# A graph layer with layer norm: the first four adjacency slabs masked by ScalarE signs, eight PSUM banks, and two groups finished straight from PSUM

## What was changed

- Slabs 0 to 3 are no longer compared with zero by VectorE in 4096 float32 elements. ScalarE takes the sign of the slab into an 8-bit float (`signs`, in the memory of `hilo`), and VectorE keeps one bit of each byte, working on 1024 words of 32 bits. The buffer of such a slab is free when the sign is made; slabs 4 to 7 are loaded on that. These four signs, masks and transposes stand inside the hidden stage, at pairs 6 to 14; their degree counts come after it.
- The aggregate has eight PSUM banks in place of four; the hidden stage's PSUM tiles lie in banks 4 to 7.
- x is loaded in four chunks in place of three, the maxima of x are taken earlier, and the scale and the splits come one pair earlier.
- ScalarE's loads run up to 12 slabs ahead of its copies in place of 8.
- The last eight tiles in place of the last four are read by VectorE straight from PSUM; the loops of the tail are unrolled.

```diff
@@ -24,12 +10,14 @@
 MARK = 4
 STAGE = 4
 RING = 8
-BANKS = 4
-X_CHUNKS = (1, 3, 4)
-TURN, SPREAD, SPLIT = 7, 8, 9
-
-MASK_AT, TURN_AT = 7, 8
-LOAD_AT = (1, 3, 5, 7)
+BANKS = 8
+X_CHUNKS = (1, 1, 2, 4)
+TURN, SPREAD, SPLIT = 6, 7, 8
+
+EARLY = (7, 9, 11, 13)
+MAX_AT = ((0, 1), (2,), (3,), (), (4, 5), (6, 7))
+LOAD_AT = (0, 1, 2, 3)
+LEAD = 12
 EPS = 1e-5
 WARM_UP = 8
 
@@ -46,7 +34,7 @@
     KC = F // P
     PAIRS = T // 2
     X_FROM = [sum(X_CHUNKS[:c]) for c in range(len(X_CHUNKS) + 1)]
-    PRELOAD = RING
+    DIRECT = T - BANKS
     assert T % RING == 0 and RING % STAGE == 0 and RING % BANKS == 0 and F == 256 and T * MARK < 256
     assert QC == GROUPS * QP * WORD and STAGE == WORD
 
@@ -73,8 +61,8 @@
 
 
         agg = ctx.enter_context(nc.psum_tensor("agg", [P, BANKS, 2 * F], F32))
-        xT_ps = ctx.enter_context(nc.psum_tensor("xT_ps", [P, 2, 2 * KC, P], F32))
-        h_ps = ctx.enter_context(nc.psum_tensor("h_ps", [P, 2, 2, F], F32))
+        xT_ps = agg[:, 4:6].rearrange("p k (j n) -> p k j n", j=2 * KC)
+        h_ps = agg[:, 6:8].rearrange("p k (j f) -> p k j f", j=2)
 
 
         x_sb = sb("x_sb", [P, T, F], F32)
@@ -105,6 +93,7 @@
         xT_sb = early[:, 1024:2048].rearrange("p (k j n) -> p k j n", k=2, j=2 * KC)
         part_max, all_max, both_max = col[:, 0:2], col[:, 2:4], col[:, 4:6]
         b_max, lead, scale, unscale, eps, warm = (col[:, i:i + 1] for i in range(6, 12))
+        signs = hilo[:].rearrange("p k f -> p (k f)").bitcast(F8).rearrange("p (r c) -> p r c", r=QUADS)
         max_rows, max_cols = agg[0:1, 2, 0:2 * P].rearrange("p (k n) -> p k n", k=2), agg[:, 3, 0:2]
 
 
@@ -118,6 +107,7 @@
         max_step, max_turned, max_spread = sem("max_step"), sem("max_turned"), sem("max_spread")
         scale_ready = sem("scale_ready")
         hi_ready, lo_ready = sem("hi_ready"), sem("lo_ready")
+        sign_made = sem("sign_made")
         mask_made, maskT_ready, deg_added = sem("mask_made"), sem("maskT_ready"), sem("deg_added")
         agg_full, agg_copied, g_ready = sem("agg_full"), sem("agg_copied"), sem("g_ready")
         deg_step = sem("deg_step")
@@ -160,7 +150,10 @@
                 load_x(sp, c, (0, 1))
             for e in range(STAGE):
                 load_adj(sp, 0, e, (0, 1))
-            with sp.Fori(1, GROUPS) as m:
+            for e in range(WORD):
+                sp.wait_ge(sign_made, e + 1)
+                load_adj(sp, 1, e, (0, 1))
+            with sp.Fori(2, GROUPS) as m:
                 for e in range(WORD):
                     sp.wait_ge(mask_made, WORD * m + (e - STAGE + 1))
                     load_adj(sp, m, e, (0, 1))
@@ -181,7 +174,7 @@
             nc.gpsimd.affine_select(out=ident, in_=ident, compare_op=ALU.not_equal, fill=1.0, base=0,
                                     pattern=[[-1, P]], channel_multiplier=1).then_inc(ident_ready, 1)
 
-            with pool.Fori(0, (T - WORD) // 2) as i:
+            with pool.Fori(0, DIRECT // 2) as i:
                 for j in range(2):
                     pool.wait_ge(agg_copied, 2 * i + (j + 1))
                     nc.gpsimd.tensor_tensor(g_sb[:, bass.ds(2 * i + j, 1), :], hilo[:, j:j + 1, 0:F], hilo[:, j:j + 1, F:2 * F],
@@ -191,7 +184,8 @@
         def _(act):
             load_x(act, 0, (2, 3))
             act.dma_start(b_sb, b.rearrange("(a f) -> a f", a=1).broadcast_to([P, F])).then_inc(w_landed, 16)
-            load_x(act, 1, (2, 3))
+            for c in range(1, len(X_CHUNKS)):
+                load_x(act, c, (2, 3))
             act.wait_ge(zeros_ready, 1)
             nc.scalar.copy(warm, eps)
 
@@ -201,31 +195,53 @@
                 nc.scalar.activation(parts[:, 2 * u:2 * u + 2, 0:F], g_sb[:, 2 * u:2 * u + 2, :],
                                      ACT.Copy, scale=scale).then_inc(hi_ready, 1)
 
+
+            def load_slab(t):
+
+                act.wait_ge(mask_made, t - STAGE + 1)
+                load_adj(act, t // WORD, t % WORD, (2, 3))
+
+            def sign_slab(t):
+
+                act.wait_ge(adj_landed[t], 16 * QUADS)
+                if t >= 1:
+                    act.wait_ge(mask_made, t)
+                nc.scalar.activation(signs, adj_f[:, t], ACT.Sign, saturate=False).then_inc(sign_made, 1)
 
             for u in range(PAIRS):
                 act.wait_ge(xT_ready, u + 1)
                 if u >= 2:
                     act.wait_ge(h_ready, u - 1)
                 nc.scalar.copy(xT_sb[:, u % 2], xT_ps[:, u % 2]).then_inc(xT_copied, 1)
-                if u + 2 < len(X_CHUNKS):
-                    load_x(act, u + 2, (2, 3))
                 if u in LOAD_AT:
                     load_adj(act, 0, LOAD_AT.index(u), (2, 3))
                 if u == SPLIT + 1:
                     act.wait_ge(scale_ready, 1)
                 for k in split_after[max(u - 1, 0)]:
                     split_hi(k)
+                if u + 1 in EARLY:
+                    sign_slab(EARLY.index(u + 1))
+                if u in EARLY:
+                    act.wait_ge(sign_made, EARLY.index(u) + 1)
+                    load_adj(act, 1, EARLY.index(u), (2, 3))
             for k in split_after[PAIRS - 1] + split_after[PAIRS]:
                 split_hi(k)
-            for t in range(STAGE, PRELOAD):
-                act.wait_ge(mask_made, t - STAGE + 1)
-                load_adj(act, t // WORD, t % WORD, (2, 3))
-
-            def copy_aggregate(t, k):
+            def copy_aggregate(t):
 
                 act.wait_ge(agg_full, t + 1)
-                act.wait_ge(g_ready, t - 1)
-                nc.scalar.copy(hilo[:, k % 2], agg[:, k]).then_inc(agg_copied, 1)
+                if t >= 2:
+                    act.wait_ge(g_ready, t - 1)
+                nc.scalar.copy(hilo[:, t % 2], agg[:, t % BANKS]).then_inc(agg_copied, 1)
+
+            for t in range(STAGE + len(EARLY), RING):
+                load_slab(t)
+            loaded = RING
+            for t in range(DIRECT):
+                copy_aggregate(t)
+                for _ in range(2):
+                    if loaded < min(t + 1 + LEAD, T):
+                        load_slab(loaded)
+                        loaded += 1
 
             def normalise(m):
 
@@ -241,29 +257,10 @@
                 nc.scalar.activation(std[:, m % 2, tiles], mv[:, m % 2, tiles, 1], ACT.Sqrt,
                                      bias=eps).then_inc(std_ready, 1)
 
-            for t in range(BANKS):
-                act.wait_ge(agg_full, t + 1)
-                if t >= 2:
-                    act.wait_ge(g_ready, t - 1)
-                nc.scalar.copy(hilo[:, t % 2], agg[:, t]).then_inc(agg_copied, 1)
-                act.wait_ge(mask_made, t + PRELOAD - STAGE + 1)
-                load_adj(act, (t + PRELOAD) // WORD, t % WORD, (2, 3))
-            with act.Fori(1, GROUPS - PRELOAD // WORD) as m:
-                for e in range(WORD):
-                    copy_aggregate(WORD * m + e, e)
-                    act.wait_ge(mask_made, WORD * m + (e + PRELOAD - STAGE + 1))
-                    load_adj(act, m + PRELOAD // WORD, e, (2, 3))
-
-
-            copies = list(range(T - PRELOAD, T - WORD))
-            for t in copies[:2]:
-                copy_aggregate(t, t % BANKS)
             for m in range(GROUPS - 1):
                 root(m)
                 if m >= 1:
                     normalise(m - 1)
-                if m + 2 < len(copies):
-                    copy_aggregate(copies[m + 2], copies[m + 2] % BANKS)
             normalise(GROUPS - 2)
 
             root(GROUPS - 1, slice(0, WORD - 1))
@@ -287,6 +284,15 @@
                     dve.wait_ge(maskT_ready, t)
                 nc.vector.tensor_scalar(mask8[:], adj_f[:, r % STAGE], 0.0, float(MARK), ALU.not_equal,
                                         ALU.mult).then_inc(mask_made, 1)
+
+            def mark_signs(t):
+
+
+                dve.wait_ge(sign_made, t + 1)
+                if t >= 1:
+                    dve.wait_ge(maskT_ready, t)
+                nc.vector.tensor_scalar(mask8[:].bitcast(U32), signs.bitcast(U32), MARK * 0x01010101, None,
+                                        ALU.bitwise_and).then_inc(mask_made, 1)
 
             def turn_mask(t, r, first):
 
@@ -335,11 +341,10 @@
             nc.vector.tensor_reduce(part_max[:, 1:2], w_sb, AX.XY, ALU.max,
                                     apply_absolute_value=True).then_inc(max_step, 1)
             nc.vector.tensor_reduce(b_max, b_sb, AX.X, ALU.max, apply_absolute_value=True).then_inc(max_step, 1)
-            max_x(0)
             for u in range(PAIRS):
+                for m in MAX_AT[u] if u < len(MAX_AT) else ():
+                    max_x(m)
                 hidden_pair(u)
-                if u < GROUPS - 1:
-                    max_x(u + 1)
                 if u == TURN - 1:
                     dve.wait_ge(x_maxed, GROUPS)
                     nc.vector.tensor_reduce(part_max[:, 0:1], x_max[:], AX.X, ALU.max).then_inc(max_step, 1)
@@ -367,17 +372,15 @@
                     dve.wait_ge(scale_ready, 1)
                 for k in split_after[u]:
```

(48 more changed lines are left out.)

## The computation

```python
def _layernorm(x, axis=-1, eps=1e-05):
    m = jnp.mean(x, axis=axis, keepdims=True)
    v = jnp.var(x, axis=axis, keepdims=True)
    return (x - m) / jnp.sqrt(v + eps)

# x: 4096 x 256, adj: 4096 x 4096, both float32; adj holds only 0.0 and 1.0
A = (adj != 0).astype(x.dtype)
hidden = x @ W + b                    # W: 256 x 256
deg = jnp.sum(A, axis=0)
x = _layernorm(x + A @ hidden / deg[:, None], axis=-1)
```

## Where the time went without the edit

| what | value |
|---|---|
| time, median of 3 runs | 295.42 us (285.51, 295.42, 298.86) |
| span of the profiled execution | 289.1 us (its own time is not listed apart from the span) |
| PE busy | 262.5 us (91%) |
| DVE busy | 230.2 us (80%) |
| ACT busy | 56.8 us (20%) |
| POOL busy | 33.9 us (12%) |
| DMA | 76.03 MB, mean 263 GB/s |

### Its profile

The page is one execution under the profiler, slowest core; times in us unless marked ns, Lnnn a source line. Parts: engine busy times, 40 slices in busy tenths (PEclk is TensorE's granted clock), DMA queues, the critical chain, the costliest instruction groups (busy, mean ns, idle before and its releaser), DMA issues.

```text
span 289.1 us, 3957 instructions
## 1 busy us (share of the span) xinstructions
PE 262.5 (91%) x1236; PEld 135.5 (47%) x1236; DVE 230.2 (80%) x298; ACT 56.8 (20%) x103; POOL 33.9 (12%) x34
## 2 busy tenths in 40 slices
PE   6499999999999999999999999999999999999100
PEld 6388886444444444444444444444444444444000
DVE  1558999999999877777677777777776789999884
ACT  2123396001010000000011000000000200164662
POOL 0000000003113110111332221111112100010000
PEclk9899999999999999999999999999999999999855
DMA  6999995999999999999999999999999940024455
GB/s 179 322 345 350 343 321 120 225 270 309 313 322 324 319 323 321 326 321 322 320 322 321 316 319 316 318 319 317 316 316 318 319 125 0 1 73 109 108 146 145
DMA packets 21802, 76.03 MB, mean 263 GB/s; under 512 B 2848, under 2 KB 3360, under 8 KB 21792
## 3 DMA queue, kind: packets, MB, share of 16 engines
q1 hardware_dynamic: 11728, 40.05, 46.4%
q10 hardware_dynamic: 10064, 35.85, 40.5%
HBM read 71.70 MB, written 4.19 MB: 262 GB/s over the span
## 4 chain that ended last, share of the span: by engine, by line
PE 66%; DVE 14%; DMA 11%; issue 5%; ACTq 1%; DVEq 1%; ACT 0%
PE agg L543 55%; PE h_ps L509 9%; DMA adj_f<-in_adj_dram 8%; DMA x_sb<-in_x_dram 4%; PE xT_ps L498 2%; DVE g_sb L415 2%; DVE stats L403 2%; DVE mask L288 2%; DVE deg L390 2%; DVE parts L331 1%; DVE mv L407 1%; DVE maskT L296 1%; DVE g_sb L427 1%; DVE newton L442 1%; DVE rstd L445 1%
## 5 line engine op out<-in xcount | busy, mean ns | idle before, releaser
L543 PE MATMUL agg<-parts,maskT 128*128 128x512 f16 x1024 | 221.4, 379 | 0.2 <-DVE maskT L296 0.2
L543 PEld LDWEIGHTS agg<-parts,maskT 128*128 128x128 fp8e5 x1024 | 100.1, 98 | 121.2 <-DVE maskT L296 0.7
L288 DVE TENSOR_SCALAR mask<-adj_f 128x4096 uint8<-128x4096 f32 x32 | 76.7, 2397 | 34.4 <-DMA adj_f<-in_adj_dram 34.4
L187 POOL TENSOR_TENSOR g_sb<-hilo 128x256 f32 x28 | 33.2, 1184 | 223.3 <-ACT hilo L228 147.6
L296 DVE STREAM_TRANSPOSE maskT<-mask 128x1024 uint32<-128x1024 uint32 x32 | 39.9, 1245 | 3.0
L307 DVE TENSOR_TENSOR deg_acc<-deg_acc,maskT 128x2048 uint16<-128x2048 uint16 x32 | 39.8, 1245 | 1.1
L228 ACT COPY hilo<-agg 128x512 f32<-128x512 f32 x24 | 14.0, 584 | 133.9 <-PE agg L543 124.2
L509 PE MATMUL h_ps<-maskT 128*128 128x256 f32 x128 | 31.2, 389 | 0.3 <-ACT maskT L209 0.3
L509 PEld LDWEIGHTS h_ps<-maskT 128*128 128x128 f32 x128 | 24.0, 197 | 3.3 <-DMA maskT<-in_L_gnn_b_dram 0.5
L234 ACT ACTIVATE g_sb<-g_sb,shift,rstd 128x256 f32<-128x256 f32 x31 | 16.0, 588 | 4.8 <-DVE shift L453 4.8
L318 DVE TENSOR_TENSOR g_sb<-h_ps,maskT 128x512 f32<-128x512 f32 x16 | 11.0, 685 | 4.6 <-PE h_ps L509 4.5
(11 more groups left out here) (40 smaller groups left out, 31.8 us busy)
## 6 DMA issues: line engine op xcount, KB each, us to landing
adj_f<-in_adj_dram SPq DMA_DIRECT2D x64, 512.0 KB, 19.8
adj_f<-in_adj_dram ACTq DMA_DIRECT2D x64, 512.0 KB, 18.6
out_dram<-g_sb SPq DMA_DIRECT2D x28, 128.0 KB, 2.0
x_sb<-in_x_dram SPq DMA_DIRECT2D x2, 512.0 KB, 12.2
x_sb<-in_x_dram ACTq DMA_DIRECT2D x2, 512.0 KB, 11.6
x_sb<-in_x_dram ACTq DMA_DIRECT2D x2, 384.0 KB, 8.9
x_sb<-in_x_dram SPq DMA_DIRECT2D x2, 384.0 KB, 8.9
out_dram<-g_sb SPq DMA_DIRECT2D x4, 96.0 KB, 1.9
```

The costliest lines, as they stand in the source:

```text
L187: nc.gpsimd.tensor_tensor(g_sb[:, bass.ds(2 * i + j, 1), :], hilo[:, j:j + 1, 0:F], hilo[:, j:j + 1, F:2 * F], ALU.add).then_inc(g_ready, 1)
L288: nc.vector.tensor_scalar(mask8[:], adj_f[:, r % STAGE], 0.0, float(MARK), ALU.not_equal, ALU.mult).then_inc(mask_made, 1)
L543: last = nc.tensor.matmul(agg[:, r % BANKS, :], words[:, k % WORD::WORD], parts[:, k, :], start=(k == 0), stop=(k == T - 1))
```

## Forecast, written ahead of the run

The prediction took the slab stream, with VectorE behind it, to bound the kernel and TensorE to be nearly as long. It summed 295.4 - 4.5 = 290.9 us and, given the scatter of earlier runs, set 290 us, range 281 to 297.

## Measured

The kernel now needs 5.8% more time.

The changed kernel takes 300.09 us (median; 298.79 to 302.14, 4 runs) beside 293.4 us for the kernel before (285.51 to 298.86, 4 runs). The ratio is 1.058, 95% interval 1.043 to 1.073: slower.

A forecast was written before the change was run, and what follows sets the result against it.

The forecast's parts named there:

- a gain of 4.5 us: Whole kernel: last slab some 6 us earlier, less 2 us in the tail, leaving 4 to 5 us; faster by over 2% had 0.42.
- The hole in the slab stream: Slab loads, 45 to 60 us: slowed because four buffers hold slabs VectorE hasn't masked yet; worth 6.5 us at 315 GB/s.
- The sign: ScalarE, hidden stage: a sign of 4096 elements costs an estimated 3 to 4 us, four of them between copies TensorE needs.
- The last slab sets the end through VectorE: End of kernel: last slab lands at 236.68 us, then VectorE works without a break; last group begins at 277.4 us.
- 4 to 6 us of stalls in the hidden stage: Hidden stage: ScalarE's four signs delay the copies that TensorE's pairs wait for, by 4 to 6 us.
- TensorE's end at 273 to 275 us: End of TensorE's matmuls: later than the earlier 269 us; still fits, as the last tile needs only some 6 us more.
- the last slab 6 us nearer: Slab stream: signs free the four buffers during the hidden stage, so the last slab lands some 6 us earlier.
- The tail: End of kernel: four more tiles read from PSUM with two VectorE operations each, about 0.5 us more per tile, 2 us.
- the other side: Hidden stage stretched 12 us or more, TensorE ending beyond 281 us, the tail hanging on it, about 300 us; slower had 0.16.

## Looking back

### Why the prediction was wrong

The forecast was 290 us, within 281 to 297, from a gain of 4.5 us; measured were 300.1 us against 293.4, a ratio of 1.058, and 1.036 when both kernels were measured again.

**What held.** The hole in the slab stream of the kernel before, 148 GB/s from 45 to 55 us, was there and had its cause in buffers that wait for masks: with the first four masks made by VectorE inside the hidden stage (x times W for 16 pairs of tiles, ahead of the first slab's product) and no signs, the stream stays at 284 GB/s or above from 7 to 226 us. In the changed kernel, too, the freed buffers filled it: by 60 us 18.06 MB had been moved against 16.46, some 5 us of stream. The sign was forecast at 3 to 4 us and takes 3.62, though the row it was taken from, 583 ns for 512 elements, gives 4.7 us in proportion and does not carry that figure alone. The last slab sets the end through VectorE: in every profile the span ends 52 to 53 us after the last slab's mask begins.

**The step that failed** is "I expect 4 to 6 us of stalls in the hidden stage and TensorE's end at 273 to 275 us". The hidden stage, up to VectorE's last split into low parts, grew by 21.7 us (51.0 to 72.7), TensorE waited 15.8 us in it for ScalarE's copies, and TensorE's end moved from 268.8 to 288.8 us. The signs were counted as four pieces of work put into ScalarE's order. They are also one end of a loop. A sign needs the one buffer of signs, which VectorE frees with its mark (the bit mask made from the sign before). The mark stood in VectorE's order behind the low splits of its pair; these wait for ScalarE's high splits, which ScalarE makes one step later; that step's copy waits behind the sign, and TensorE waits for the copy. So nearly everything in a round ran one after another, and the signs came 9.9 to 10.7 us apart (26.48, 37.17, 47.07, 57.74 us), where two pairs of tiles took 4.3 us before.

**The main cause of the slowdown is this hand-over.** Moving VectorE's mark ahead of the bias add of its pair, with the same signs in the same buffer, took the median from 303.5 to 294.1 us on one chip (ratios to the kernel before 1.036 and 1.010), the end of the stage from 72.7 to 64.0 us and TensorE's end from 290.2 to 280.6. Three sign buffers in place of one brought the end of the stage to 62.7 us; that kernel took 293.3 us beside 292.4 for the kernel before. That leaves the stage 11.7 to 13 us longer than before. With VectorE making all four masks in the same places and no signs, it still ended at 59.7 us, 8.7 us later than before; the signs without the closed loop (mark moved, or three buffers) end it 3 to 4 us later than that. By these differences, from one profile each, the 21.7 us divide into 8.7 to 10 us for the closed loop, which the forecast held at nothing, 3 to 4.3 for the signs as work, and 8.7 for the four early masks as such; the last two alone are twice the 4 to 6 us of the forecast. In time the moved mark gave back 2.5 of the 3.6% by which the changed kernel was slower. The signs saved VectorE time that the stage did not get back.

**TensorE's clock paid a part.** In the timeline of TensorE in the changed kernel:

```profile
43.58 1.89 PE L512 MATMUL agg<-maskT 128*128 128x256 f32 x8
...
51.21 3.78 PE L512 MATMUL agg<-maskT 128*128 128x256 f32 x8 [5.31 <-ACT maskT L215]
```

Eight hidden matmuls took 3.78 us after TensorE had waited 5.31 us for ScalarE's copy, and so did eight others after a wait of 4.01 us; they took 1.89 us where it had not waited, and 1.99 us after two shorter waits. The granted clock was 0.74 from 45 to 55 us, where it had been 1.00. The Trainium skill gives two levels in "TensorE: Matmul & The Clock Gate" (Part 1, What's actually happening), 1.2 and 2.4 GHz, the lower after idling; the trace agrees. Both longer sets stand in the chain of waits, so an estimated 2 x 1.89 = 3.8 us of the 21.7 went to the lower clock.

**The second error** was to let the freed buffers bring the last slab 6 us nearer. They free one round only. Slabs 4 to 7 landed during the stage, and then slab 8 had to wait for the mask of slab 4, which VectorE makes after the stage and after four degree counts. It came at 78.1 us, 11.8 us later than before (66.3), and the stream fell to 33 GB/s; from 60 to 100 us it moved 213 GB/s against 313. The hole of the kernel before was not removed but moved and deepened. Even with VectorE's masks, which filled it, the mask of slab 4 came at 65.1 us, hardly earlier than before. What a filled hole is worth at the end is not shown. The rest of the change, with slab 0 alone masked early and by VectorE, kept a hole (248 and 218 GB/s), and yet its last slab was masked at 229.76 us, against 229.85 with VectorE's four early masks; their times were 285.4 and 285.8 us, their streams 330 and 324 GB/s.

**The tail**, with four more tiles read straight from PSUM, was forecast to cost 2 us. It cost 0.2: 52.6 us from the last slab's mask to the end against 52.4.

**What lay in the text and was priced too low**: the other side was named as a stage longer by 12 us or more, TensorE done after 281 us with the tail hanging on it, and 300 us. The longer stage and the late TensorE came, and "slower" had 0.16. That the time agrees to the microsecond is luck. Signs and masks without the closed loop made the stage 11.7 to 13 us longer, with TensorE's end at 280.6 us where the mark was moved, and that kernel took 294 us; the loop, which the text did not name, did the rest. And in the profiled execution the tail hung on the last slab: the end at 300.4 us lies 5 us behind what TensorE's end and the 6.6 us of the last tile would have allowed.

**What stays open.** Part of the 11.15 us by which the last slab came later is a slower stream: 309 GB/s from 100 to 220 us against 319, worth an estimated 5 us over the 165 us behind the hole (165 x 10/309). The three profiles of kernels without signs ran at 319 to 330 GB/s, the four with signs at 294 to 311. The loop behind the stage is the same code with signs and with VectorE's masks, and the kernel before alone spread from 284.9 to 298.2 us on one chip, but no run changed the rate by itself. So it stays open whether the signs slow the later stream, and what the three-buffer kernel (293.3 us) loses against VectorE's masks (285.8 us, same chip) beyond its 3 us longer stage. It is not needed for the slowdown: TensorE's end at 288.8 us and the 6.6 us after it hold the changed kernel above 295 us at any rate, and none of its eight runs took less than 298.5. And at nearly the same rate, 309 and 311 GB/s, the last slab was masked at 247.8 us in the changed kernel and at 238.5 with the mark moved ahead.

### What to carry to other kernels

Moving work to an idle engine adds its hand-over to the order of both engines. Before pricing the work, follow the single buffer around: who frees it, what stands ahead of that in the freeing engine's order, and whether that waits for the engine that wants the buffer. If the circle closes, move the release ahead or add a buffer. And freeing a ring of buffers early is worth one round only, unless the next round's release comes earlier too.

### What the runs showed of the hardware

ScalarE's sign of 4096 float32 elements per partition into an 8-bit float took 3.62 us, and VectorE's bit mask of the 1024 words of the result 0.69 us, against 2.36 us for VectorE's direct comparison: the two-step way is longer in sum, 4.3 us. The Trainium skill's formula for an ACTIVATE with immediate operands ("ScalarE: Activation LUTs", What ACT_TABLE_LOAD costs), 186 ns + 0.833 ns an element, gives an estimate of 3598 ns; the trace agrees, with 3616 ns.

The rate of a long load stream on one core differed from profile to profile: 294 to 330 GB/s from 100 to 220 us in seven profiles of six kernels, 309 and 297 in two of the same kernel, with the DMA engines shown as fully busy in all of them.
